# Graph attention on eight cores: other banks for the late projections, masks on VectorE, another order of words and own rows

### What does this kernel compute?

```python
h = (x @ W.T + b).reshape(N, H, DH).transpose(1, 0, 2)      # N 6144, H 8, DH 64
a = jnp.einsum('hnd,hdk->hnk', h, aw)
scores = leaky_relu(a[:, :, 0][:, :, None] + a[:, :, 1][:, None, :], 0.2)
p = softmax(where(adj > 0, scores, -1e9), axis=2); p = where(adj > 0, p, 0)
out = einsum('hij,hjd->hid', p, h).transpose(1, 0, 2).reshape(N, H * DH)
return layernorm(x + out)
```

### What was edited?

The packing of the row words is moved from step 3 to step 0 and that of the column words from step 4 to step 1; their spreading by TensorE and ScalarE, and the first product, come two steps sooner. The first six masks are made by VectorE (`compare_mask`) and no longer by ScalarE, which loads its Exp table ahead of them. Late projections from tile 20 on cycle through four banks, two of them in `s_ps[1]`; the last four use two. Own rows are loaded and biased at other places.

```diff
@@ -39,17 +39,29 @@
 VALUES_OF = tuple((EARLY + j,) + tuple(i for i in range(EARLY) if EARLY_STEPS[i] == j) for j in range(LATE))
 VALUES_AT = tuple(i for step in VALUES_OF for i in step)
 PLACE_OF = tuple(VALUES_AT.index(k) for k in range(TILES))
-BANK_OF = tuple(k % PS_H if k < EARLY + LEADING else PS_H // 2 + k % 2 for k in range(TILES))
+LATE_BANKS = (2, 3, 4, 5)
+LAST_BANKS = (2, 3)
+
+
+def bank_of(k):
+
+    q = k - EARLY - LEADING
+    if q < 0:
+        return k % PS_H
+    return LAST_BANKS[k % 2] if k >= TILES - 4 else LATE_BANKS[q % len(LATE_BANKS)]
+
+
+BANK_OF = tuple(bank_of(k) for k in range(TILES))
 DVE_REST_EVERY = 4
 TAKES_FIRST, TAKES_AFTER = 11, 5
 YS = 4
-MASKS_FIRST = 3
-ATTENDS_FROM, ATTENDS_UNTIL = 6, 45
+DVE_MASKS = 6
+ATTENDS_FROM, ATTENDS_UNTIL = 4, 45
 WORDS_AHEAD = 6
 EDGE = 9
 PLACE_FIRST_AT = 30
-S_WORDS_AT = 5
-SPREAD_AT = 4
+S_WORDS_AT = 3
+SPREAD_AT = 2
 RAW_FREE_AT = 44
 FEW = RING - RAW
 def den_groups():
@@ -68,8 +80,8 @@
 
 
 DEN_GROUPS = den_groups()
-OWN_AFTER = (26, 28, 36, 38, 44, 46)
-BIASED_AT = (18, 19, 23, 24, 28, 29)
+OWN_AFTER = (28, 30, 43, 45, 47, 47)
+BIASED_AT = (20, 21, 27, 28, 30, 31)
 OWN_SLOTS = 2
 PLACE_AT = 34
 WARMING = 16
@@ -123,7 +135,7 @@
 
 def masks_by(j):
 
-    return min(TILES, MASKS_FIRST + 1 + 7 * j // 4)
+    return min(TILES, DVE_MASKS + 7 * j // 4)
 
 
 def dens_for(m):
@@ -187,6 +199,7 @@
     moments, spread = sb("moments", [P, RT, 2, 6]), sb("spread", [P, RT, 2])
     std, rstd, shift = sb("std", [P, RT]), sb("rstd", [P, RT]), sb("shift", [P, RT])
     eps, step, spare = sb("eps", [P, 1]), sb("step", [P, 1]), sb("spare", [P, 1])
+    spare_act = sb("spare_act", [P, 1])
     h_bound, inv_bound, h_scale = sb("h_bound", [P, 1]), sb("inv_bound", [P, 1]), sb("h_scale", [P, 1])
     part_max, all_max = sb("part_max", [P, STATS]), sb("all_max", [P, STATS])
     top = sb("top", [STATS, 1])
@@ -236,7 +249,8 @@
 
     acc = [ctx.enter_context(nc.psum_tensor(f"acc{k}", [P, BANKS, 512], f32)) for k in range(2)]
     s_ps = [ctx.enter_context(nc.psum_tensor(f"s_ps{k}", [P, 1024], f32)) for k in range(2)]
-    ps_h = [acc[BANK_OF[k] // BANKS][:, BANK_OF[k] % BANKS, :] for k in range(TILES)]
+    h_banks = [acc[k // BANKS][:, k % BANKS, :] for k in range(PS_H)] + [s_ps[1][:, k * 512:(k + 1) * 512] for k in range(2)]
+    ps_h = [h_banks[BANK_OF[k]] for k in range(TILES)]
     ps_s = [s_ps[k // 2][:, k % 2 * 512:k % 2 * 512 + 2 * SC] for k in range(PS_S)]
     ps_wa = s_ps[1][:, 0:(KB + 1) * SC].rearrange("p (k s) -> p k s", s=SC)
     ps_top = s_ps[1][0:STATS, 0:P]
@@ -262,7 +276,7 @@
     sums_set, args_set, exps_set, halves_set, words_packed, g_scaled = (
         sem("sums_set"), sem("args_set"), sem("exps_set"), sem("halves_set"), sem("words_packed"), sem("g_scaled"))
     den_set, dens_led, dens_split = sem("den_set"), sem("dens_led"), sem("dens_split")
-    masks_made = sem("masks_made")
+    masks_made, masks_compared = sem("masks_made"), sem("masks_compared")
     s_spread, s_placed = sem("s_spread"), sem("s_placed")
     rows_turned, rows_out, rows_stored, s_loaded = sem("rows_turned"), sem("rows_out"), sem("rows_stored"), sem("s_loaded")
     scaled, leads_split, rests_split = sem("scaled"), sem("leads_split"), sem("rests_split")
@@ -282,6 +296,13 @@
     def rows_of(b):
         return range(b * PER_BANK, (b + 1) * PER_BANK)
 
+    def wait_mask(engine, i):
+
+        if i < DVE_MASKS:
+            engine.wait_ge(masks_compared, i + 1)
+        else:
+            engine.wait_ge(masks_made, i - DVE_MASKS + 1)
+
     with nc.Block() as block:
 
         @block.sync
@@ -296,7 +317,7 @@
 
             def load_raw(i):
                 if i >= RAW:
-                    sp.wait_ge(masks_made, i - RAW + 1)
+                    wait_mask(sp, i - RAW)
                 sp.dma_start(raw[:, i % RAW, :], adj_tiles[VALUES_AT[i]]).then_inc(raw_loaded[i % RAW], 16)
 
             def store_own(k):
@@ -326,8 +347,9 @@
             sp.dma_start(bias_row[:, :], t["b"].broadcast_to([P, F_OUT])).then_inc(bias_loaded, 16)
             for i in range(TILES):
                 load_raw(i)
-                if i in OWN_AFTER:
-                    load_own(OWN_AFTER.index(i))
+                for k in range(RT):
+                    if OWN_AFTER[k] == i:
+                        load_own(k)
 
             sp.wait_ge(rows_out, 1)
             sp.dma_start(t["s_rows"], s_rows[:, :]).then_inc(rows_stored, 16)
@@ -392,6 +414,9 @@
                     pe.wait_ge(h_out, holder + 1)
                 elif holder is not None:
                     pe.wait_ge(scaled, PLACE_OF[holder] + 1)
+                elif BANK_OF[i] >= PS_H:
+                    pe.wait_ge(rows_out, 1)
+                    pe.wait_ge(all_set, 1)
                 x = x_parts(i)
                 for kb in range(KB):
                     if i == 0:
@@ -502,7 +527,7 @@
                 if freed_by(n):
                     act.wait_ge(tiles_done, freed_by(n))
                 if h == 0 and slot_of(n) >= FEW:
-                    act.wait_ge(masks_made, TILES)
+                    act.wait_ge(masks_made, TILES - DVE_MASKS)
                 nc.scalar.activation(word[:, slot_of(n), :], s_sb[:, h % 2, :], ACT.Relu,
                                      bias=neg_r_word[:, tile_at(h, m), h:h + 1]).then_inc(excess_set, 1)
 
@@ -563,15 +588,14 @@
                 if taken < EARLY and i >= (TAKES_FIRST + taken if taken < FIRST else min(PROJECTS_AT[taken - FIRST] + TAKES_AFTER, TILES - 1)):
                     take_h(taken)
                     taken += 1
-            act.wait_ge(step_set, 1)
-            for i in range(MASKS_FIRST):
-                make_mask(i)
+            act.wait_ge(step_set, 2)
+            nc.scalar.activation(spare_act[:, :], eps[:, :], ACT.Exp)
             act.wait_ge(args_set, 1)
             nc.scalar.activation(s_expo[:, :], s_arg[:, :], ACT.Exp, scale=ALPHA - 1.0).then_inc(exps_set, 1)
             act.wait_ge(args_set, 2)
             nc.scalar.activation(g[:, :, :].rearrange("p t h -> p (t h)"), r_arg[:, :], ACT.Exp, scale=ALPHA).then_inc(exps_set, 1)
             nc.scalar.activation(r_expo[:, :], r_arg[:, :], ACT.Exp, scale=1.0 - ALPHA).then_inc(exps_set, 1)
-            masks, seen = MASKS_FIRST, 0
+            masks, seen = DVE_MASKS, 0
             for j in range(LATE):
                 for m in values_of_step(j):
                     lead_values(m)
@@ -611,7 +635,7 @@
                             act.wait_ge(heads_added, h - 1)
                         take_sums(h - 1)
                 lift(h, held)
-            nc.scalar.activation(spare[:, :], eps[:, :], ACT.Sqrt, bias=eps[:, 0:1])
+            nc.scalar.activation(spare_act[:, :], eps[:, :], ACT.Sqrt, bias=eps[:, 0:1])
             act.wait_ge(heads_added, HEADS - 1)
             for b in range(BANKS):
                 act.wait_ge(banks_done, b + 1)
@@ -668,6 +692,10 @@
                 nc.vector.tensor_tensor(y[:, m % YS, :, :], own,
                                         scaled_g[:, i, :].unsqueeze(2).broadcast_to([P, HEADS, DH]), ALU.mult).then_inc(scaled, 1)
 
+            def compare_mask(i):
+                dve.wait_ge(raw_loaded[i % RAW], slot_count(i, RAW))
+                nc.vector.tensor_scalar(mask[:, VALUES_AT[i], :], raw[:, i % RAW, :], 0, None, ALU.is_gt, saturate=False).then_inc(masks_compared, 1)
+
             def add_bias(k):
                 dve.wait_ge(own_loaded[k % OWN_SLOTS], slot_count(k, OWN_SLOTS))
                 dve.wait_ge(bias_loaded, 16)
@@ -679,7 +707,7 @@
                 if freed_by(n):
                     dve.wait_ge(tiles_done, freed_by(n))
                 if h == 0:
-                    dve.wait_ge(masks_made, m + 1 if slot_of(n) < FEW else TILES)
+                    wait_mask(dve, m if slot_of(n) < FEW else TILES - 1)
                 nc.vector.scalar_tensor_tensor(
                     out=word[:, slot_of(n), :], in0=s_ps[h % 2][:, 0:ROWS], scalar=r_word[:, k, h:h + 1],
                     in1=mask[:, k, :], op0=ALU.max, op1=ALU.mult).then_inc(dve_words, 1)
@@ -767,19 +795,24 @@
                 dve.wait_ge(words_packed, 2)
                 nc.vector.tensor_scalar(neg_r_word[:, :, :], r_word[:, :, :], -1.0, None, ALU.mult).then_inc(words_packed, 1)
 
+            compare_mask(0)
+            compare_mask(1)
             top_stats()
             arguments()
+            compare_mask(2)
             scale_factors()
             seen = 0
             for j in range(LATE):
                 for m in values_of_step(j):
                     scale_values(m)
+                if j < DVE_MASKS - 3:
+                    compare_mask(3 + j)
                 if j in BIASED_AT:
                     add_bias(BIASED_AT.index(j))
-                if j == LEADING - 1:
+                if j == 0:
                     dve.wait_ge(exps_set, 1)
                     pack(s_expo[:, :], s_arg[:, :], s_lead[:, :], s_word[:, :], words_packed, 0)
-                if j == LEADING:
+                if j == 1:
```

(2 more changed lines are left out.)

### What does the profiler show before the change?

One profiled execution on the slowest core, in us unless ns is written; L12 is line 12 of the kernel. 1 busy time (PEld: TensorE's weight loads), 2 busy tenths in 40 slices (PEclk: granted clock), 3 DMA queues, 4 the chain that ended last, 5 costly groups with the idle time before them and its releaser, 6 DMA issues.

```text
span 426.5 us, 12967 instructions; the slowest of 8 cores (418.3 to 426.5 us)
## 1 busy us (share of the span) xinstructions
PE 367.2 (86%) x5633; PEld 281.8 (66%) x5633; DVE 342.8 (80%) x467; ACT 350.7 (82%) x480; POOL 328.5 (77%) x276
## 2 busy tenths in 40 slices
PE   6899999969999869849878988889989889798781
PEld 2565554435555544525778978889989889797781
DVE  2367998687565645554999999999999999999865
ACT  4555777987989957384899999999999999999953
POOL 2564993455867756397699999999899999999971
PEclk9969999988999997998999999998999999999987
DMA  7978996684697493610401001001001010000003
GB/s 185 304 179 181 243 278 209 174 235 134 187 244 201 144 238 120 177 47 2 139 2 40 3 3 40 2 3 40 2 3 40 2 41 3 2 3 3 2 2 148
DMA packets 19175, 42.69 MB, mean 100 GB/s; under 512 B 2176, under 2 KB 2224, under 8 KB 19120
## 3 DMA queue, kind: packets, MB, share of 16 engines
q1 hardware_dynamic: 19120, 41.88, 35.4%
HBM read 39.23 MB, written 2.65 MB: 98 GB/s over the span
## 4 chain that ended last, share of the span: by engine, by line
ACT 35%; PE 28%; POOL 19%; DMA 7%; issue 5%; DVE 3%; SPq 1%; POOLq 0%; DVEq 0%; ACTq 0%
PE acc L400 19%; ACT word L506 15%; POOL word L855 14%; ACT word L512 12%; PE acc L450 4%; DMA raw<-adj_t_dram 4%; ACT mask L496 2%; PE acc L452 2%; DMA x_in<-x_t_dram 2%; POOL place L865 2%; POOL place L860 2%; ACT sums L553 1%; PE s_ps L382 1%; ACT place L546 1%; DMA x_biased_dram<-res 1%
## 5 line engine op out<-in xcount | busy, mean ns | idle before, releaser
L450 PE MATMUL acc<-place,word 128*128 128x130 f16 x2304 | 214.1, 222 | 43.5 <-POOL word L855 27.6
L450 PEld LDWEIGHTS acc<-place,word 128*128 128x128 bf16 x2304 | 204.3, 99 | 54.0 <-POOL word L855 30.6
L683 DVE SCALAR_TENSOR_TENSOR word<-s_ps,r_word,mask 128x768 f32<-128x768 f32 x253 | 236.7, 1003 | 1.8 <-ACT s_sb L517 1.8
L855 POOL TENSOR_TENSOR word<-word,mask 128x768 f32<-128x768 f32 x131 | 201.9, 1571 | 28.5 <-ACT word L512 27.0
L452 PE MATMUL acc<-place,word 128*128 128x65 f16 x2304 | 211.9, 194 | 0.0
L452 PEld LDWEIGHTS acc<-place,word 128*128 128x128 f16 x2304 | 203.6, 99 | 3.0 <-issue 0.4
L400 PE MATMUL acc<-w_parts,place 128*128 128x512 f16 x576 | 139.6, 395 | 3.8 <-DVE w_parts L689 1.9
L506 ACT ACTIVATE word<-s_sb,neg_r_word 128x768 f32<-128x768 f32 x131 | 122.2, 937 | 0.9 <-PE acc L452 0.9
L512 ACT ACTIVATE word<-word,r_word 128x768 f32<-128x768 f32 x131 | 122.0, 937 | 0.5
L400 PEld LDWEIGHTS acc<-w_parts,place 128*128 128x128 f16 x576 | 55.0, 101 | 68.4 <-issue 9.6
L865 POOL TENSOR_TENSOR place<-y,place 128x512 f16<-128x512 f32 x48 | 56.2, 1184 | 32.8 <-ACT place L546 32.8
(11 more groups left out here) (91 smaller groups left out, 147.5 us busy)
## 6 DMA issues: line engine op xcount, KB each, us to landing
raw<-adj_t_dram SPq DMA_DIRECT2D x48, 384.0 KB, 5.1
x_in<-x_t_dram SPq DMA_DIRECT2D x48, 256.0 KB, 5.2
s_sb<-s_rows_dram SPq DMA_DIRECT2D x7, 384.0 KB, 3.6
res<-x_dram SPq DMA_DIRECT2D x6, 256.0 KB, 6.1
out_dram<-res SPq DMA_DIRECT2D x6, 256.0 KB, 2.2
place<-w_t_dram SPq DMA_DIRECT2D x4, 256.0 KB, 6.1
place<-w_n_dram SPq DMA_DIRECT2D x1, 1024.0 KB, 11.6
x_biased_dram<-res SPq DMA_DIRECT2D x4, 256.0 KB, 3.0
```

The costliest lines, as they stand in the source:

```text
L450: nc.tensor.matmul(out, hi[:, i * P:(i + 1) * P], v, start=m == 0 and place == 0, stop=False, skip_group_check=True)
L683: nc.vector.scalar_tensor_tensor(out=word[:, slot_of(n), :], in0=s_ps[h % 2][:, 0:ROWS], scalar=r_word[:, k, h:h + 1], in1=mask[:, k, :], ...
L855: nc.gpsimd.tensor_tensor(tile, tile, mask[:, tile_at(h, m), :], ALU.mult).then_inc(pool_words, 1)
```

### What were the times without the change?

| what | value |
| --- | --- |
| median of 3 runs | 426.41 us (425.07 to 428.01) |
| the profiled execution's own time, its span | 428.52 us, 426.5 us (core 5, the slowest) |
| spans of the 8 cores | 418.3 to 426.5 us |
| busy: PE, DVE, ACT, POOL | 367.2, 342.8, 350.7, 328.5 us |
| mask (L496, ACT), 48 of them | 42.8 us, 923 ns each; idle before 13.8 us, for raw tiles |
| word on DVE (L683); on ACT (L506 and L512); on POOL (L855) | 1003; 937 and 937; 1571 ns each |
| scaled values on DVE (L668) | 689 ns each; idle before 45.2 us, for PE |

### What happened to the run time?

Slower: a run takes 4.1% more time than it did.

| what | before | after |
| --- | --- | --- |
| median, 4 runs each | 426.25 us (425.07 to 428.01) | 442.88 us (441.71 to 447.74) |
| ratio to before, 95% interval | 1 | 1.0408 (1.0321 to 1.0496) |
| span of the profiled execution | 426.5 us | 439.7 us |
| last late projection ends | 203.3 us | 214.6 us |

A forecast was written before the change was run, and what follows sets the result against it. The prediction took TensorE, held up twice, to bound the stretch from 70 to 204 us. It summed 426.4 + 3 - 11 = 418.4 us and predicted 418.5 us, 8 in 10 between 411 and 427.

The forecast's parts named there:

- The start: First product of the late projections: first word ready near 92 us, 2.2 us sooner, but net 3 us lost.
- two more at 2.59 us each: Two late projections not yet done when the first word is ready at 92 us (five, not seven): 5.2 us.
- the term of 3 us: Net loss forecast where the first product begins, from the sooner word and two projections fewer done by then.
- The late part: 143 to 204 us: with most own-row traffic behind raw load 43 and four banks, 11 us of 17.7 go.
- idle time of 143 to 204 us: TensorE idle 12.6 us there, put down to raw loads waiting behind own-row stores; lower clocks cost about 5 us more.
- The strongest way to the other side: Late idle from ScalarE-GpSimd chain, only 2 us return; raw ring starved 4 us: 431.5 us; slower by over 1%: 0.11.
- The second half: Part of the 431.5 us case: the late sixth mask starves the raw ring for 4 us, beside the 3 us lost.
- ScalarE's relief: The six masks moved to VectorE take 5.5 us off ScalarE, mostly as slack.

### Why was the prediction wrong?

The prediction forecast 418.5 us (411 to 427) and 442.9 us were measured. The main cause of the loss is that the first product was moved from step 6 to step 4 while the denominator columns (the columns that sum up a row's weights, which a product needs beside its word and its values) were still finished in groups of about five values. At steps 9, 12, 15 and 18 a product of head 0 then needed a group made in that same step, and at steps 6, 22 and 25 one made in the step before. TensorE waited there until the work in front of the group had gone through VectorE, ScalarE and GpSimd: 21.8 us of waits from 69 to 216 us (13.5 us of them at the first four steps), where the kernel before had 11.7. The groups' own input was ready at 78 us; they were late only by their place in the order. With the first product back at step 6 and all else as changed the kernel took 416.2 us, 26.7 us less; with the products left at step 4 but the groups cut finer, 417.3 us; with the products at step 6 and the groups cut coarser, 447.0 us. With the sooner words and products alone added to the kernel before it took 446.0 us.

- **The start (words sooner, a loss of 3 us).** The order of events was right. The first product came at 90.8 us with five projections done where the kernel before had seven, for 92 us predicted. Yet this was not what cost: the step that failed is that the prediction priced the sooner product by its start alone, as "two more at 2.59 us each", and put its later waits at nothing. What it left out is worth 25.6 us: the whole change took 442.9 us, and 417.3 us with only the groups cut finer, which is 1.2 us from the forecast (in part by luck: the loss of 3 us at its start did not show, and the gain of 11 us was some 2 us too high). It never asked what a product two steps sooner needs at each later step, and how old that is. The answer is in the source, in the list of group ends beside the list of products per step, and no row of the kernel before shows it as such. Nor does the term of 3 us show: with the first product at step 4 and the groups cut finer the kernel took 417.3 us, with it at step 6 and the groups as they were 416.2 us, and the intervals of the two overlap.
- **The late part (11 us back).** The mechanism was right and its size nearly: with the own rows' new order alone the kernel took 416.8 us, 8.9 us less than the one before, and the waits for raw tiles fell from 13.8 to 2.3 us. The forecast of 11 us was thus some 2 us too high. In the whole change those waits fell to 1.4 us too, but little of the time came back: sooner words and products alone took 446.0 us (1.0444 of the kernel before, 1.0392 to 1.0496) and the whole change 442.9 us (1.0408, 1.0321 to 1.0496). Of 9 us at most some 3 were left, and as the intervals overlap, perhaps none. In this kernel a stall taken away inside a ring of engines that stalls elsewhere gave little.
- **Where the idle time of 143 to 204 us came from.** The prediction put it down to the stores. The kernel before has five waits for values in the late projections (133 to 191 us), all at steps whose group was one step old, and ScalarE came late to some of them because of raw tiles, which waited behind the stores. With the own rows moved alone the wait that had stood at 159 us (3.50 us) was gone, the one at 191 us (3.85 us) had shrunk to 0.88 us, and the three others took 0.7 to 1.2 us. So 7 of the 10.9 us of these waits went with the new order of the own rows alone. Whether finer groups alone would have removed them as well was not tried.
- **The strongest way to the other side.** It had 431.5 us, from a late part that gives back little and a sixth mask that starves the raw tiles. The late part did give back little in the changed kernel, but not because the stores were innocent: alone, the new order of the own rows gave 8.9 us. The second half did not happen (ScalarE waited 1.4 us in all for raw tiles). No way to over 440 us was seen, for the same reason as above: the waits of the products were taken as something that the change could only shorten.
- **Four banks, six masks on VectorE, words packed sooner.** Together they are worth little: with all three, the late own rows and the products at step 6 the kernel took 416.2 us (0.9785, 0.9744 to 0.9826), with the own rows alone 416.8 us (0.9779, 0.975 to 0.9807). What each is worth by itself was not tried.
- **The clock.** Behind some of the waits TensorE's granted clock was at the lower of its two levels (1.2 and not 2.4 GHz) for a while: from 143 to 160 us, with the 4.83 us wait in it, the mean was 0.83, and the twelve matmuls of the projection behind that wait took 4.30 us and not 2.75 us. The four waits of 2.7 to 3.2 us at 102, 116, 129 and 160 us were followed by projections of 2.75 us, but the one of 2.39 us at 176 us by one of 4.00 us and the one of 2.87 us at 191 us by one of 4.75 us. The Trainium skill, "TensorE: Matmul & The Clock Gate", section "What's actually happening", says that an idle array falls to half rate and has to be busy again before it is released; with that the trace agrees: the slower projections all stand behind waits, though not every wait is followed by one.

### What carries over to other kernels?

Before moving a consumer earlier in a software pipeline, write down for each step every input that it waits for and the step in which that input is finished, batched side results too: in this kernel an age of zero (finished in the very step that needs it) brought a wait each time, of 2.7 to 6.3 us, and an age of one step left little slack for a late tile. On engines that run in the order written, a batch is as old as what stands in front of it, even if its own inputs are ready, so a finer cut (eight more small operations on ScalarE and on GpSimd here) was worth 25 us. Making the whole batch ahead of the loop would be another way, and was not tried. And try the parts of a change apart: here one part gave 9 us and another took 20.

### What was not expected of the hardware?

The six masks on VectorE took 0.549 us each (one int32 source in SBUF, 128 x 768, fp8 out) where ScalarE takes 0.923 us for the same tile; the prediction reckoned ScalarE's relief only. That is 0.71 ns per element of a row, where the words, of the same size but with two sources, one of them in PSUM, take VectorE 1.003 us, 1.31 ns per element. The Trainium skill, "VectorE: DVE Perf Modes", section "The perf-mode tier table (the rule you actually need)", lists `tensor_scalar` on fp32 data in SBUF at twice the base rate. The masks' source is int32 and their output fp8, and the measured time, a little over half of the words', agrees with such a rate.
